# Row statistics and normalised rows within the attention, biases of the experts by turned shares

### What is the reference?

```python
x = x + gnn0(layernorm(x), adj, adj, ...)        # three graph attention heads, two GRU cells
# _L0_ffn_ref: 30 iterations on f = layernorm(x), after the attention
    h = h + 0.01 * tanh(h)
    h = h * sigmoid(h)
    h = layernorm(h) * ln_w + ln_b
    h = h @ W.T + b
x = x + f
x = x + relu(adj @ poly(layernorm(x)) + node @ b)
# mixture of 8 experts, on layernorm(x), top 2
for e in range(8):
    h = gelu(tokens @ w1[e] + b1[e])
    y = h @ w2[e] + b2[e]
    out = out + combine[:, e:e + 1] * y
```

### Which lines change?

Within the attention's loop VectorE takes the statistics of tile t-2 at step t, moments each quad, and from step 20 on two normalised rows a step; GpSimd takes the powers. The weights of the feed-forward stage are made at the attention's start, from loads that stand there. `ffn_weights` is gone. The dense block loads its cell weights inside its loop, and has the statistics of its own rows there. Ahead of the first gathers of logits GpSimd takes 4 gathers of values where it took 8, and the store of the logits waits for one copy and not for two. In the expert stage the eight bias products of a group (3 rows of bf16 each) become one product of the turned shares with a block matrix of b2, whose result VectorE adds.

```diff
-GAP_VALUES = 8
+GAP_VALUES = 4
+NORMAL_FROM = TILES - 12
 # attend, sync
+            sp.wait_ge(packed, 1)
+            sp.dma_start(k.e_dram..., e_pack[:, :, :]).then_inc(stored, 16)
             sp.wait_ge(packed, 2)
-            sp.dma_start(k.e_dram..., e_pack[:, :, :]).then_inc(stored, 16)
...
-            for to, of in ((wt, "ffn_wt"), (ln_w, "ln_w"), (ln_b, "ln_b"), (b_row, "ffn_b")):
+            for to, of in (... the same four, and (w1t[:, :], "w1t"), (bk[:, :], "bk"), (k.poly_w1[:, 0:KPOLY], "w1")):
 # attend, gpsimd
+            def power(q):
+                pool.wait_ge(f_var, q + 1)
+                nc.gpsimd.tensor_tensor(k.rstd[:, quad_of(q)], k.var[:, quad_of(q)], k.minus_half[:, quad_of(q)],
+                                        ALU.pow).then_inc(f_rstd, 1)
             for q in range(4, QUADS):
                 fetch(q)
+                if q == QUADS - 1:
+                    power(0)
+                    power(1)
+                    power(2)
                 value_gathers(k, d, pool, range(values[q - 3], values[q - 2]))
+            for q in range(3, QUADS):
+                power(q)
 # attend, vector, ahead of the bias preparation of the cells
+            dve_.wait_ge(f_loaded, 16 * 7)
+            nc.vector.tensor_scalar(w_scaled[:, :], wt[:, :], ln_w[:, 0:1], None, ALU.mult).then_inc(f_scaled, 1)
+            nc.vector.memset(mean_row[:, :], 1.0 / C).then_inc(f_scaled, 1)
+            nc.vector.tensor_scalar(ln_b3[:, :], k.ones[:, 0:3], ln_b[:, 0:1], None, ALU.mult).then_inc(f_scaled, 1)
+            dve_.wait_ge(f_averaged, 3)
+            nc.vector.tensor_copy(k.poly_w1[:, KPOLY:], bank_poly)
+            nc.vector.tensor_tensor(k.ffn_wc[:, :], w_scaled[:, :], bank_mean, ALU.subtract)
+            link(nc.vector.tensor_copy(bias3[:, :], bank_bias))
+            three_parts(k, link, "ffn_bias", bias3[:, :], k.ffn_bias[:, :], st).then_inc(f_made, 1)
 # attend, vector, the loop
+            def statistics(t):
+                dve_.wait_ge(done, t + 1)
+                tile_stats(k, k.x, slice(t, t + 1))
+                if t % QUAD == QUAD - 1:
+                    layer_moments(k, dve_, link, f_var, slice(t - QUAD + 1, t + 1))
+            def normal_row(t):
+                dve_.wait_ge(f_rstd, t // QUAD + 1)
+                nc.vector.tensor_scalar(k.f0[:, t, :], k.x[:, t, :], k.mean[:, t:t + 1], k.rstd[:, t:t + 1],
+                                        ALU.subtract, ALU.mult)
             for t in range(TILES):
                 q = t // QUAD + 1
+                if t >= 2:
+                    statistics(t - 2)
+                if t >= NORMAL_FROM:
+                    normal_row(2 * (t - NORMAL_FROM))
+                    normal_row(2 * (t - NORMAL_FROM) + 1)
                 if t >= 1:
                     inner(t - 1)
...
+            statistics(TILES - 2)
             inner(TILES - 1)
             for number in range(5):
                 blend(TILES - 1, number)
+            statistics(TILES - 1)
+            for t in range(2 * (TILES - NORMAL_FROM), TILES):
+                normal_row(t)
 # attend, tensor: four products for the weights, then ahead of the first tile
+            pe.wait_ge(f_made, 1)
 # dense_attend, scalar
-            cells.load(act, d)
             turning.start(act)
             with flagged(k, act) as (t, rank):
+                act.wait_ge(finished, rank + 1)
+                act.sem_inc(k.paced, 1)
+                cells.load(act, d)
 # dense_attend, tensor
-            pe.wait_ge(cells.loaded, 16 * 7)
             with flagged(k, pe) as (t, rank):
...
-def ffn_weights(k, d):
...
-def normalise(k, eng, x, to, rsd):
...
 # expert stage, vector
-        dve_.wait_ge(w_in, 16 * WEIGHTS)
-        in_parts = Link(dve_, split)
-        in_parts(three_parts(k, in_parts, "moe_b2", b2_rows[:, :], b2[:, :], st))
-        dve_.sem_inc(split, 1)
...
+        def add_bias(g):
+            dve_.wait_ge(second, g * LEAVES + LEAVES)
+            dve_.wait_ge(mixed, g * MIXES + MIXES - 1)
+            xg = k.x[:, bass.ts(g, QUAD), :]
+            nc.vector.tensor_tensor(xg, xg, bank_2[(g * LEAVES + EXPERTS) % 4][:, :]..., ALU.add).then_inc(mixed, 1)
...
             route(g, b, link)
+            if g > 0:
+                add_bias(g - 1)
 # expert stage, tensor
         def leave(g, m):
-            nc.tensor.matmul(bank_2[m % 4][:, :], k.ones_bf[0:3, :], bias, start=True, stop=False)
...
+        def turn_share(g, b):
+            pe.wait_ge(shared, g + 1)
+            nc.tensor.transpose(bank_share, share[b]..., k.ident[:, :]).then_inc(share_turned, 1)
+        def biases(g):
+            pe.wait_ge(share_put, g + 1)
+            bank_free(g, EXPERTS)
+            nc.tensor.matmul(bank_2[(g * LEAVES + EXPERTS) % 4][:, :], share_t[:, :], b2_blocks[:, :],
+                             start=True, stop=True).then_inc(second, 1)
...
             leave(g, EXPERTS - 1)
             if g + 1 < QUADS:
+                pe.wait_ge(share_put, g + 1)
                 rout(g + 1, 1 - b)
+            biases(g)
 # expert stage, scalar, after the sixth gelu of a group
+            nc.scalar.activation(share_t[:, :], bank_share, ACT.Copy).then_inc(share_put, 1)
```

More of the change, by code:

```diff
@@ L224, in extract @@
         LATE = 2 * QUAD
-        a = [k.sb(f"adj_rows{i}", [P, NODES], stack=st) for i in range(BUFFERS)]
+        a = [k.f0[:, :, :].rearrange("p t c -> p (t c)")]
+        a += [k.sb(f"adj_rows{i}", [P, NODES], stack=st) for i in range(1, BUFFERS)]
         signs = [k.sb(f"signs{i}", [P, NODES], BF16, stack=st) for i in range(SIGNS)]
@@ L861, in __init__ @@
         self.k, self.d, self.acc = k, d, acc
-        self.rows_sb = k.sb("d1_rows", [P, NODES], stack=stack)
+        self.rows_sb = k.f0[:, :, :].rearrange("p t c -> p (t c)")
         self.mask = [k.sb(f"d1_mask{i}", [P, NODES], BF16, stack=stack) for i in range(2)]
@@ L1066, in attend @@
         bias_all = [k.sb(f"att_bias_all{i}", [P, 5 * C], stack=st) for i in range(2)]
+        wt, ln_w, ln_b, b_row = k.ffn_in
+        w_scaled, mean_row = k.sb("ffn_w_scaled", [P, C], stack=st), k.sb("ffn_ones_mean", [P, P], stack=st)
+        ln_b3, bias3 = k.sb("ffn_ln_b3", [P, 3], stack=st), k.sb("ffn_bias3", [3, C], stack=st)
+        w1t, bk = k.sb("poly_w1t", [KPOLY, C], stack=st), k.sb("poly_bk", [KPOLY, C], stack=st)
+        f_loaded, f_scaled, f_averaged, f_made = (
+            k.sem("ffn_loaded"), k.sem("ffn_w_scaled_s"), k.sem("ffn_averaged"), k.sem("ffn_weights_made"))
+        f_var, f_rstd = k.sem("ln1_var"), k.sem("ln1_rstd")
         new_rows = k.sb("att_new_bias_rows", [3, 2 * C], stack=st)
@@ L1074, in attend @@
         bank_e = k.ps("att_bank_e", [P, 512], st)
+        bank_mean, bank_bias, bank_poly = bank_g[0][:, 1, 0:C], bank_g[1][0:3, 0, 0:C], bank_s[:, 0:C]
         bank_w = k.bank_six
@@ L1105, in _ @@
             dense.sync(sp)
+            sp.wait_ge(packed, 1)
+            sp.dma_start(k.e_dram.rearrange("(p t) c -> p t c", t=TILES), e_pack[:, :, :]).then_inc(stored, 16)
             sp.wait_ge(packed, 2)
-            sp.dma_start(k.e_dram.rearrange("(p t) c -> p t c", t=TILES), e_pack[:, :, :]).then_inc(stored, 16)
             sp.dma_start(k.ecol_dram.rearrange("c (p t) -> p c t", t=TILES), e_col[:, :, :]).then_inc(col_stored, 16)
             t1 = k.t1_dram.rearrange("(p t) c -> p t c", t=TILES)
-            wt, ln_w, ln_b, b_row = k.ffn_in
-            for to, of in ((wt, "ffn_wt"), (ln_w, "ln_w"), (ln_b, "ln_b"), (b_row, "ffn_b")):
-                sp.dma_start(to[:, :], d[of]).then_inc(k.ffn_loaded, 16)
+            for to, of in ((wt[:, :], "ffn_wt"), (ln_w[:, :], "ln_w"), (ln_b[:, :], "ln_b"), (b_row[:, :], "ffn_b"),
+                           (w1t[:, :], "w1t"), (bk[:, :], "bk"), (k.poly_w1[:, 0:KPOLY], "w1")):
+                sp.dma_start(to, d[of]).then_inc(f_loaded, 16)
             for m in range(PAIRS):
@@ L1366, in _ @@
             dense.tensor(pe)
+            pe.wait_ge(f_loaded, 16 * 7)
+            nc.tensor.matmul(bank_poly, w1t[:, :], bk[:, :], start=True, stop=True).then_inc(f_averaged, 1)
+            pe.wait_ge(f_scaled, 3)
+            nc.tensor.matmul(bank_mean, mean_row[:, :], w_scaled[:, :], start=True, stop=True).then_inc(f_averaged, 1)
+            nc.tensor.matmul(bank_bias, ln_b3[:, :], wt[:, :], start=True, stop=False)
+            nc.tensor.matmul(bank_bias, k.ones[0:1, 0:3], b_row[:, :], start=False, stop=True).then_inc(f_averaged, 1)
             pe.wait_ge(w_in, 16 * WEIGHTS)
@@ L1463, in dense_attend @@
         x_in = k.sem("d2_x_in")
+        st6, mean1, both1, dif1, sq1, var1, rstd1 = (
+            k.sb(f"d2_ln_{n}", [P, 6 if n == "stats" else 1], stack=st)
+            for n in ("stats", "mean", "both", "dif", "sq", "var", "rstd"))
+        var_made, rstd_made = k.sem("d2_var_made"), k.sem("d2_rstd_made")
+        LINKS = 2 + 4 * HEADS + 7
         table_in, loaded, finished = k.sem("d2_table_in"), k.sem("d2_loaded"), k.sem("d2_finished")
@@ L1503, in _ @@
```

(119 more changed lines are left out.)

### What did one profiled run look like?

The page is one execution under the profiler, slowest core; times in us unless marked ns, Lnnn a source line. Parts: engine busy times, 40 slices in busy tenths (PEclk is TensorE's granted clock), DMA queues, the critical chain, the costliest instruction groups (busy, mean ns, idle before and its releaser), DMA issues.

```text
span 1307.1 us, 23741 instructions
## 1 busy us (share of the span) xinstructions
PE 1105.4 (85%) x5835; PEld 722.6 (55%) x5836; DVE 1051.6 (80%) x4722; ACT 822.3 (63%) x1647; POOL 880.5 (67%) x970
## 2 busy tenths in 40 slices
PE   5787785269999852999999999999989994699998
PEld 4433343135656531777777777777754442355555
DVE  5657766157878649999999999999998997589896
ACT  2756662036676523999999999999944441244443
POOL 3057777677777404999999999999953325666640
PEclk9766665569999885999999999999999997699999
DMA  9899994301000001000000000000000001111110
GB/s 345 357 401 364 396 403 118 84 2 14 11 13 14 9 25 66 2 0 0 0 0 0 0 0 0 0 0 0 1 1 17 17 17 33 45 51 48 49 37 17
DMA packets 37914, 96.54 MB, mean 74 GB/s; under 512 B 20770, under 2 KB 26959, under 8 KB 33362
## 3 DMA queue, kind: packets, MB, share of 16 engines
q1 hardware_dynamic: 15438, 80.45, 15.5%
q0 software_dynamic: 12288, 13.10, 4.8%
q10 hardware_dynamic: 10116, 2.16, 0.9%
HBM read 89.14 MB, written 6.54 MB: 73 GB/s over the span
## 4 chain that ended last, share of the span: by engine, by line
PE 53%; DVE 3%; POOL 2%; ACT 1%; issue 1%; DMA 0%; ACTq 0%; DVEq 0%; POOLq 0%
PE bank L1817 19%; PE bank L1972 8%; PE bank L1806 8%; PE bank L1814 6%; PE bank L2288 5%; PE bank L2277 3%; PE bank L2286 2%; POOL yg L781 1%; ACT L2331 1%; DVE x L2180 1%; PE bank L1962 1%; DVE stats L161 1%; PE bank L2296 0%; PE bank L2264 0%; ACT moe_hidden L2331 0%
## 5 line engine op out<-in xcount | busy, mean ns | idle before, releaser
L1817 PE MATMUL bank<-ffn_wc,ffn_turned 128*128 128x128 f32 x1920 | 279.0, 289 | 0.0
L1817 PEld LDWEIGHTS bank<-ffn_wc,ffn_turned 128*128 128x128 f32 x1920 | 233.1, 192 | 54.8 <-issue 54.8
L1784 POOL TENSOR_TENSOR ffn_rstd<-ffn_moments,minus_half 128x4 f32<-128x4 f32 x240 | 241.5, 1006 | 23.8 <-DVE ffn_moments L1773 18.9
L1764 DVE BATCH_NORM_STATS2 ffn_stats<-ffn_silu 128x6 f32<-128x128 f32 x960 | 199.5, 270 | 1.1 <-ACT ffn_silu L1731 1.1
L1791 POOL TENSOR_TENSOR ffn_scaled<-ffn_silu,ffn_rstd 128x384 f32<-128x384 f32 x240 | 198.7, 828 | 0.0
L1752 DVE SCALAR_TENSOR_TENSOR ffn_blend<-ffn_tanh,bank 128x512 f32<-128x512 f32 x232 | 159.6, 688 | 23.5 <-ACT ffn_tanh L1725 6.5
L1806 PE MATMUL bank<-ident,ffn_scaled 128*128 128x128 f32 x960 | 145.5, 275 | 24.2 <-POOL ffn_scaled L1791 24.2
L1731 ACT ACTIVATE ffn_silu<-ffn_blend 128x512 f32<-128x512 f32 x240 | 151.0, 629 | 0.0
L331 ACT ACTIVATE signs<-adj_rows 128x4096 bf16<-128x4096 f32 x32 | 115.3, 3616 | 54.9 <-DMA adj_rows<-in_adj 54.9
L1736 ACT ACTIVATE ffn_turned<-bank 128x512 f32<-128x512 f32 x240 | 143.3, 597 | 8.1 <-PE bank L1806 7.2
L781 POOL DMA_INDIRECT g<-t_rows,idx x96 | 91.8, 957 | 81.8 <-DVE idx L436 45.1
(11 more groups left out here) (342 smaller groups left out, 1912.7 us busy)
## 6 DMA issues: line engine op xcount, KB each, us to landing
adj_rows<-in_adj SPq DMA_DIRECT2D x32, 2048.0 KB, 13.6
x<-in_x SPq DMA_DIRECT2D x2, 1024.0 KB, 6.4
own_h<-t_rows SPq DMA_DIRECT2D x16, 128.0 KB, 2.2
y_rows<-y SPq DMA_DIRECT2D x8, 256.0 KB, 2.0
out<-x SPq DMA_DIRECT2D x8, 256.0 KB, 2.0
g<-t_rows,idx POOLq DMA_INDIRECT x96, 7.0
val<-in_adj,value_idx POOLq DMA_INDIRECT x96, 2.9
eg<-e_rows,idx POOLq DMA_INDIRECT x96, 2.5
```

The costliest lines, as they stand in the source:

```text
L1764: ins = nc.vector.bn_stats(stats[j % 2][:, q, 0:6], act_out[j % QUADS][:, q, :])
L1784: nc.gpsimd.tensor_tensor(rstd[j % 4][:, :], moments[j % 4][:, :, 1], k.minus_half[:, 0:QUAD], ALU.pow).then_inc(s_rstd, 1)
L1817: mm = nc.tensor.matmul(out, turned_sb[j % 2][:, q * C:(q + 1) * C], k.ffn_wc[:, :], start=False, stop=(q == QUAD - 1))
```

### How long did it take before?

| | before |
|---|---|
| times, us | 1307.74, 1314.10, 1317.78 (median 1314.1) |
| profiled execution, us | 1308.82 |
| its span, us | 1307.1 |
| mean granted TensorE clock | 0.89 |
| PE busy | 1105.4 us (85%) |
| DVE busy | 1051.6 us (80%) |
| ACT busy | 822.3 us (63%) |
| POOL busy | 880.5 us (67%) |

### Faster or slower?

Change in run time: +1.1%.

The kernel after takes 1326.5 us (median of 4 runs, 1321.8 to 1327.8) beside 1311.4 us of the kernel before in the same comparison (4 runs, the three shown ahead and one more). The ratio is 1.011, 95% interval [1.0075, 1.0146]: 15 us slower, where 20 us faster was forecast. The profiled execution has a span of 1325.1 us beside 1307.1, 18.0 us more.

The account below looks back on a forecast made before the run. The prediction took the kernel as serial around the change, with 29.5 us between attention and feed-forward on the path. Serial stretch 20.5 + first logits 1.5 + expert stage 2 - attention 4 = 20 us off 1314.1: 1294 us, range 1283 to 1304.

Parts of the forecast that it names:

- The strongest way to the other side: Attention: statistics ahead of the gate products lengthen each of 32 tiles by 0.8 us, 26 us, giving 1316 us; no separate chance.
- VectorE's extra work in the attention, 4 us: Attention loop: about 20 us of statistics, moments and rows fit VectorE's idle share, except in the last twelve tiles; 4 us charged.
- The serial stretch, 29.5 to 9 us: Last x to first tanh: 3.5 us stay behind the last x and 5.5 of 10.5 us of block ends; 20.5 us saved.
- The first logits, 1.5 us earlier: Attention's start: four fewer gathers ahead of the first logits, for which VectorE waits 3.7 us, bring some 1.5 us.
- The expert stage, 2 us from the last group and nothing from the others: Expert stage: 64 bias products leave TensorE, VectorE's 0.7 us additions cancel that except in the last group, 2 us saved.

### Why was the prediction wrong?

**The main cause.** The change put the powers of the row statistics into GpSimd's order behind its last logits' gathers, and asked for the first normalised row about five tiles before GpSimd gets there. VectorE stood for 32.3 us at one row, from 408 to 441 us, and the attention's pipeline with it. First logits to last x took 236.8 us in place of 204.5. With the powers moved ahead in GpSimd's order and nothing else changed, the kernel took 1300.6 us (ratio to before 0.990) where the changed kernel takes 1326.5; with the rows taken behind the last tile 1298.9 us; with rows and powers both last 1295.1 us (ratio 0.986).

**The step that failed.** The prediction charged the attention with VectorE's extra work, 20 us of instructions against VectorE's idle share, and put 4 us on the path. It counted what VectorE executes and not what it waits for: the power was taken as ready when the row asks. The diff has both ends: the first row at step 20 of 32, and the powers behind the gathers of the eighth quad in an in-order engine that is busy 30.5 us of every 40 and whose gathers start every 1.25 us. In the kernel before GpSimd's last gathers end at 446 us, when the attention is at its tile 25 or so; an instruction put behind the 24 gathers ahead of the last twelve cannot run before about 430 us, while step 20 begins near 401. That subtraction was to be had from the trace and would have shown the stop with about 30 us.

**The strongest way to the other side** was told as 0.8 us more in each of the 32 tiles, 1316 us. The time came out beyond it, but by another mechanism: the first 18 intervals between tiles took 107.2 us beside 107.0 us (5.9 us each on average, where about 5 was assumed). The extra work of these tiles cost nothing that can be seen.

**VectorE's extra work in the attention, 4 us.** The size was fair as far as single traces can tell. With only statistics and moments in the loop (rows and powers last) the attention from first logits to last x took 207.2 us beside 204.5, and 1.5 us of that is a longer wait for the last gathers of values (5.3 and 3.8 us); two more traces with the old attention loop took 205.2 and 206.5 us. The 24 rows in the loop cost some 3 us more: 213.7 us with the rows in the loop and the powers early, 210.7 us with the rows behind it, at nearly the same wait for values (8.5 and 8.1 us). What the prediction lacked is GpSimd's share: that wait stands in the kernel before too, so GpSimd's gathers are already late there, and each power ahead of them adds its 1 us. With three powers ahead the wait was 8.1 us.

**The serial stretch, 29.5 to 9 us.** It fell to 14.2 us. The part behind the last x, 3.5 us by the forecast, measured 3.4. The other part failed: of the 10.5 us between the blocks 5 were put down to the seven weight loads of the dense block, which the change moves into its empty loop. The loads went and the gap stayed, 10.9 us. It is two changes of block, into the dense block and out of it. In the kernel with the powers earlier the gap was 11.2 us; with the dense block left out of that program too it was 6.3 us, and the median fell by 6.5 us (ratios to before 0.990 and 0.986, with overlapping intervals). The kernel before shows the price of one: at the change from extraction to attention GpSimd idles 5.9 us with nothing between.

**The first logits, 1.5 us earlier.** Counted from the attention's start they came 0.8 us later. The gathers did begin earlier, but VectorE now waits there for seven small loads of the feed-forward stage (four of them stood there before, and nothing in the attention waited for them). The last landed 11.4 us after VectorE was ready for it, and VectorE then made the feed-forward weights first, 5.3 us; the bias preparation ended 26.3 us into the attention in place of 24.0.

**The expert stage, 2 us from the last group and nothing from the others.** The last group gave 2.9 us, the seven others nothing in sum (155.9 us both times), but not, as forecast, because VectorE is almost without a gap there: in the kernel before TensorE was busy 20.6 us of a group's 22.0, VectorE 20.0. Without the bias products a group at full granted clock took 21.3 to 21.7 us, 0.3 to 0.7 us less. But the granted clock, 1.00 in every group behind the first before the change, now fell in several of them, and a group at 0.83 took 23.3 us; the two cancelled. Another 3.0 us came ahead of the first routing, where the forecast had nothing. There 6.8 us of splitting the biases on VectorE are gone, and the first power stands one gather earlier on GpSimd. The kernel before with this part alone was 5.7 us faster (ratio 0.9967 [0.9938, 0.9996]). In its trace too that stretch was 3.2 us shorter, and the seven groups took 153.9 us.

**The attention's start, of which the prediction said nothing.** It came 6.2 us later in the profiled execution. The change also allocates the normalised rows f0 ahead of the attention and uses their place as the first of the three buffers of adjacency rows in the extraction. The kernel before with this place of the buffer alone had a ratio of 1.0005 [0.9981, 1.0028], so the place costs at most 0.3%, 3.7 us; eight traces begin the attention between 243.7 and 253.1 us, kernels with the old place at 243.7 and 245.9, with the new one at 246.9 to 253.1. Why no trace with the new place begins early stays open.

### What carries over to other kernels?

When work moves into a running pipeline, count for each engine not only the busy time that it gets but the time at which each value is asked for and the place of its producer in the producer's own order: an in-order engine that issues gathers back to back is a queue tens of microseconds long. Put the small instruction where its input is ready, or ask for its result behind the pipeline; here both brought back over 25 us. Before a gap at the end of a block is put down to the loads that stand in it, look for another change of block in the same trace and compare. Where work leaves TensorE and the time stays, compare the granted clock group by group before another engine is named as the limit.

### What did the runs show of the hardware?

- The stop cost clock as well. TensorE was all but idle from 411 to 443 us; its granted clock, 1.00 from 360 to 400 us, was 0.50 from 440 to 450 us, the lower of its two levels (1.2 GHz), and 0.90 in the ten microseconds behind. A pair of products took 1.49 us there in place of 0.81. The two tile intervals behind the stop were 8.2 and 9.4 us, where the kernel before has 5.9 and 7.7; no run tells the clock's part in that from the other work of these tiles.
- Taking work off TensorE can cost it clock. The two traces with eight bias products in each expert group have a granted clock of 1.00 in all groups behind the first, and each of these takes 22.0 us. All six traces without the products have groups at 0.83 to 0.96 beside some at 1.00: 21.3 to 21.7 us at 1.00, 23.2 or 23.3 us at 0.83 or 0.84. TensorE was busy 20.6 us of 22.0 in the former and 18.1 to 18.4 us of 21.3 to 21.7 in the latter at full clock. One of the six is the kernel before with the change of the expert stage alone. Over the seven groups the six traces took 153.9 to 157.2 us, the two 155.7 and 155.9.
- A change of block costs 5 to 6 us even where the block's loop has no rows: VectorE idled 11.2 us for two of them and 6.3 us for one, GpSimd 5.9 us at the change from extraction to attention. With 32 rows on VectorE behind the last tile, 8.3 us in one run, the two cost 6.4 us behind the last row in place of 11. The rest passed while VectorE was still at work; by what mechanism no run here shows.
- Gathers of GpSimd that ran while VectorE split the biases took longer. The first three of the expert stage in the kernel before, and in the kernel after, where VectorE has no split to do:
```profile
1097.82 1.79 POOL L781 DMA_INDIRECT yg<-y_rows,idx  x1 [2.29 <-DMA y_rows<-y]
1099.92 1.53 POOL L781 DMA_INDIRECT yg<-y_rows,idx  x1 [0.30 <-issue]
1101.76 1.51 POOL L781 DMA_INDIRECT yg<-y_rows,idx  x1 [0.30 <-issue]
```
```profile
1121.79 1.22 POOL L783 DMA_INDIRECT yg<-y_rows,idx  x1 [2.35 <-DMA y_rows<-y]
1123.31 0.94 POOL L783 DMA_INDIRECT yg<-y_rows,idx  x1 [0.30 <-issue]
1124.56 0.94 POOL L783 DMA_INDIRECT yg<-y_rows,idx  x1 [0.30 <-issue]
```
  The fourth gather starts 5.8 us behind the first in the one and 4.0 us in the other; that is 1.7 us of the 3.0 us ahead of the first routing. The Trainium skill (GPSIMD Engine Reference, Specifications) has GpSimd share its SBUF interfaces with VectorE, with contention where VectorE's instructions have two SBUF inputs or run in a 2-port performance mode; the longer gathers agree, but no run isolated the split's instructions.
